# A vision block on one core: the placement of tokens moves from the mix into the next attention

## The edit

The float16 copy is made with a second exponential in the first 16 steps and in every fourth step after them (37 steps of 100, 40 before). Slots and tile experts of image b leave the mix and are made in twelve pieces at steps 12 to 30 of attention b+1, on a chain of their own. The first part of the first normalisation stands among products 14 to 18. TensorE and ScalarE turn and copy the first keys ahead of the last token sum, and the last tokens are turned after step 1 of the attention. The steps at which expert groups and further keys are handled shift by one or two. All loops over images are written out.

```diff
     def twice(g):
-        return g % 5 in (1, 3)
+        return g < 16 or g % 4 == 1
...
-    TURN_STEPS = (15, 33, 51, 70)
+    TURN_STEPS = (17, 35, 53, 71)
...
-    LATE_TURN = {2: 1, 10: 2, 12: 3}
-    KEYS_AT = {8: 4, 15: 8}
+    LATE_TURN = {3: 1, 9: 2, 10: 3}
+    KEYS_AT = {8: 4, 16: 8}
+    HIGH_AT = {1: 1, 7: 2}
...
# TensorE, in each attention
+                    if g == 1:
+                        turn_tokens(b, NCP - 1)
                     if g in LATE_TURN:
                         turn(b, LATE_TURN[g])
...
# TensorE, at the end of the mix
                 if tok:
                     turn_tokens(t, NCP - 2)
-                    token_sums(t, NCP - 1)
+                    token_sums(t, NCP - 1, range(0, KT - 1))
                     turn(t, 0)
-                    turn_tokens(t, NCP - 1)
+                    token_sums(t, NCP - 1, range(KT - 1, KT))
...
# TensorE; the same in the other engines
-            with pe.Fori(0, B - 1) as b:
+            for b in range(0, B - 1):
                 attention(b, True)
                 mix(b, True, True)
...
# ScalarE, at the end of the mix
                 if tok:
-                    sums_out(t, NCP - 1)
                     high_parts(t, 0)
                     keys_out(t, 0)
+                    sums_out(t, NCP - 1)
...
# ScalarE, in the attention
-                high_parts(b, 1)
...
-                    if g == 7:
-                        high_parts(b, 2)
+                    if g in HIGH_AT:
+                        high_parts(b, HIGH_AT[g])
...
# VectorE
+            PLACE = {12: place_shift, 13: place_tiles, 14: place_ends, 15: place_record, 17: place_late,
+                     19: place_rows, 21: place_mine, 22: place_slots, 24: place_experts, 26: place_onehot,
+                     28: lambda b: place_bias(0), 30: place_table}
...
-                pieces = {4: (residual, second_center), 6: (second_norm,), 13: (choose,), 15: (place_record, place_counts),
-                          16: (place_tiles, place_slots), 17: (place_experts,)}
+                pieces = {4: (residual, second_center), 6: (second_norm,), 13: (choose,), 17: (place_counts,)}
...
-                    if n == 17:
+                    if n == 14:
                         add_bias(t, 0)
-                    if n == 18 and post:
-
-                        dve.wait_ge(s_rl, b + 1)
-                    if n in (18, 19):
-                        norm_step(t, 0, 2 * (n - 18), tokc.link)
-                        norm_step(t, 0, 2 * (n - 18) + 1, tokc.link)
+                        if post:
+
+                            dve.wait_ge(s_rl, b + 1)
+                    if 14 <= n < 18:
+                        norm_step(t, 0, n - 14, tokc.link)
+                    if n == 18:
+                        low_parts(t, 0)
...
                 if tok:
                     for c in range(NCP):
                         products(t, c, then)
-                    low_parts(t, 0)
                     tokc.ends()
...
# VectorE, in the attention
                 add_bias(b, 2)
                 add_bias(b, 3)
-                low_parts(b, 1)
                 for g in range(STEPS):
...
+                    if g == 1:
+                        low_parts(b, 1)
                     if 2 <= g < 6:
                         norm_step(b, 2, g - 2, normc.link)
-                    if g == 8:
+                    if g == 7:
                         low_parts(b, 2)
+                    if b and g in PLACE:
+                        PLACE[g](b - 1)
```

More of the change, by code:

```diff
@@ L315, in vit_block_kernel @@
         s_dp = sem("vector_post_chain")
+        s_dq = sem("vector_place_chain")
         s_df = sem("vector_expert_chain")
@@ L436, in _ @@
             write_rows(0)
-            with sp.Fori(1, B - 1) as b:
+            for b in range(1, B - 1):
                 sp.wait_ge(s_scat, b * (16 * NT))
@@ L548, in _ @@
             load_image(0)
-            with pool.Fori(0, B - 1) as b:
+            for b in range(0, B - 1):
                 next_image(b)
@@ L590, in tap_logits, with token_sums @@
                                      start=True, stop=True).then_inc(s_z2, 1)
-            def token_sums(t, c):
+            def token_sums(t, c, kts=range(KT)):
                 if c == 0:
                     pe.wait_ge(s_h1, t * NCP + NCP)
-                else:
+                elif kts[0] == 0:
                     pe.wait_ge(s_sum, t * NCP + c)
-                for kt in range(KT):
+                for kt in kts:
                     n = c * KT + kt
@@ L640, in turn_records @@
                 if r == 0:
-                    pe.wait_ge(s_ej, FROM + i)
+                    pe.wait_ge(s_ej, 2 * i + (1 if p == 0 else 2))
                     settle(pe)
@@ L848, in _ @@
             mix(B - 1, True, False)
-            with pe.Fori(0, 3) as p:
+            for p in range(0, 3):
                 last_experts(p)
@@ L1010, in _ @@
             mix(-1, False, True)
-            with act.Fori(0, B - 1) as b:
+            for b in range(0, B - 1):
                 attention(b, True)
@@ L1016, in _ @@
             mix(B - 1, True, False)
-            with act.Fori(0, 3) as p:
+            for p in range(0, 3):
                 last_experts(p)
@@ L1025, in _ @@
             normc = Chain(dve, s_dn, s_settled, 34)
-            postc = Chain(dve, s_dp, s_settled, 59)
+            postc = Chain(dve, s_dp, s_settled, 29)
+            placec = Chain(dve, s_dq, s_settled, 29)
             expc = Chain(dve, s_df, s_settled, 16)
@@ L1030, in over @@
                 return v.unsqueeze(2).broadcast_to([P, k or v.shape[1], n])
-            for start, v in ((s_slot, FROM), (s_el, FROM), (s_ej, FROM), (f_o, FROM2)):
+            for start, v in ((s_slot, FROM), (s_el, FROM), (s_ej, FROM2), (f_o, FROM2)):
                 dve.sem_inc(start, v)
@@ L1220, in _ @@
             ones = em[:, 5, :]
[L1223 to L1231, removed]
             def place_counts(b):
@@ L1245, in place_counts, with place_shift @@
                                              pre[:, :, 0:NT].rearrange("p e t -> p t e"), ALU.add))
+            def place_shift(b):
+                link = placec.link
+                link(nc.vector.tensor_copy(fbias[:, :, 0:HT], fbias[:, :, FT:LT]))
+                nc.vector.tensor_copy(ej[:, 0:HT], ej[:, FT:LT]).then_inc(s_ej, 1)
+                dve.wait_ge(s_ej, 2 * b + 3)
             def place_tiles(b):
-                link = postc.link
+                link = placec.link
                 link(nc.vector.tensor_copy(n, pre[:, :, NT]))
@@ L1252, in place_tiles, with place_ends @@
                 link(nc.vector.tensor_copy(tiles, emi[:, :]))
+            def place_ends(b):
+                link = placec.link
                 link(nc.vector.memset(ones, 1.0))
@@ L1256, in place_tiles, with place_record, place_late @@
                 link(nc.vector.tensor_scalar(first, first, float(P), -1.0, ALU.mult, ALU.add))
-            def place_slots(b):
-                link = postc.link
+            def place_record(b):
+                link = placec.link
+                esum = st[:, 10, :]
+                dve.wait_ge(s_lex, b + 1)
+                link(nc.vector.tensor_reduce(esum, lex[:, :, :], AX_X, ALU.add))
+                link(nc.vector.reciprocal(rec[:, :, COL_P], esum))
+                link(nc.vector.tensor_copy(rec[:, :, COL_ID], idf[:, :]))
+                link(nc.vector.tensor_scalar(idf[:, :], idf[:, :], float(N), None, ALU.add))
+            def place_late(b):
+                link = placec.link
                 link(nc.vector.tensor_tensor(pen[:, :, :], cnt[:, :, :],
@@ L1263, in place_slots, with place_rows @@
                                              ALU.is_gt, ALU.mult))
+            def place_rows(b):
+                link = placec.link
                 link(nc.vector.tensor_tensor(cnt[:, :, :], cnt[:, :, :],
@@ L1266, in place_slots, with place_mine @@
                 link(nc.vector.tensor_tensor(cnt[:, :, :], cnt[:, :, :], pen[:, :, :], ALU.add))
+            def place_mine(b):
+                link = placec.link
                 link(nc.vector.tensor_tensor(cnt[:, :, :], cnt[:, :, :], hot[:, :, :], ALU.mult))
                 link(nc.vector.tensor_reduce(slotf[:, :], cnt[:, :, :], AX_X, ALU.add))
+            def place_slots(b):
+                link = placec.link
                 link(nc.vector.tensor_tensor(slotf[:, :], slotf[:, :], pastend[:, :], ALU.add))
@@ L1277, in place_experts, with place_onehot, place_bias, place_table @@
                 link(nc.vector.tensor_reduce(ejf[:, :], ehot[:, :, :], AX_X, ALU.add))
+            def place_onehot(b):
+                link = placec.link
                 link(nc.vector.tensor_scalar(ejf[:, :], ejf[:, :], float(E - 1), None, ALU.min))
                 link(nc.vector.tensor_tensor(ehot[:, :, :], eidx[:, :, :], over(ejf[:, :], E), ALU.is_equal))
[L1281 to L1286, removed]
-                nc.vector.tensor_copy(ej[:, HT:LT], ejf[:, :]).then_inc(s_ej, 1)
```

(26 more changed lines are left out.)

## The computation

```python
def reference(x, ...):                       # x: (16, 64, 56, 56)
    t = _unfold3x3(x)                        # 3136 tokens an image, 576 values
    h1 = relu(einsum('bld,dc->blc', t, W1) + b1)
    s = sigmoid(einsum('blc,cd->bld', h1, W2) + b2)
    h = einsum('bld,dc->blc', t * s, W3) + b3
    h = concatenate([cls_tok, h], axis=1)    # N = 3137 tokens, D = 64
    y = _layernorm(h)
    h = h + softmax(y @ y.T / sqrt(64)) @ y
    z = _layernorm(h)
    # mixture of 8 experts, top 1, with a capacity over all 16 images:
    idx = argmax(softmax(z @ gate_w + gate_b)); prb = its probability
    pos = running count of tokens of the same expert - 1; kept = pos < C
    hmid = relu(buf @ w1 + b1); ybuf = hmid @ w2 + b2
    return h + nan_to_num(ybuf[idx, pos] * (prb * kept))
```

## The kernel as it stood

| what | value |
| --- | --- |
| time, median of 3 runs | 4560.43 us (4539.02 to 4574.32) |
| profiled execution, its time | 4553.27 us |
| its span | 4551.2 us |
| busy: TensorE, VectorE, ScalarE, GpSimd | 84%, 77%, 64%, 28% |
| chain that ended last: TensorE, VectorE, issue, ScalarE | 58%, 20%, 11%, 8% |
| mean granted TensorE clock | 0.918 |

### One profiled run, no edit

How to read it: one execution, slowest core, us unless ns; L and a number is a source line. 1 busy time by engine, 2 the same in 40 slices (tenths; PEclk the granted TensorE clock), 3 DMA queues, 4 the chain that set the end, 5 groups by cost and what they waited for, 6 DMA issues and landing times.

```text
span 4551.2 us, 86609 instructions
## 1 busy us (share of the span) xinstructions
PE 3829.3 (84%) x26016; PEld 2348.1 (52%) x26017; DVE 3485.0 (77%) x5710; ACT 2905.8 (64%) x5965; POOL 1279.9 (28%) x1066
## 2 busy tenths in 40 slices
PE   3896979979697897979979797897979979797966
PEld 1553636546364554636546364554636546363646
DVE  3887878778787887868778787887868788787872
ACT  1775848667484765838667484765838567584843
POOL 1023231223313223231223313223231223323135
PEclk9998989989898998979989899998979989898975
DMA  4202012020200212002020200202002020200001
GB/s 78 34 23 44 18 28 43 23 45 27 50 20 23 45 28 44 21 25 42 19 39 24 43 20 19 41 24 35 19 19 41 19 35 23 42 18 17 13 20 28
DMA packets 175535, 139.13 MB, mean 31 GB/s; under 512 B 78704, under 2 KB 153660, under 8 KB 175033
## 3 DMA queue, kind: packets, MB, share of 16 engines
q0 software_dynamic: 44560, 79.86, 9.8%
q1 hardware_dynamic: 130472, 53.08, 4.8%
HBM read 91.60 MB, written 60.40 MB: 33 GB/s over the span
## 4 chain that ended last, share of the span: by engine, by line
PE 58%; DVE 20%; issue 11%; ACT 8%; SPq 1%; DVEq 1%; POOL 1%; DMA 0%; ACTq 0%; POOLq 0%
PE ps L730 18%; PE ps L695 17%; PE ps L574 5%; PE ps L672 4%; PE ps L660 3%; PE ps L588 3%; PE ps L603 3%; DVE att L1338 3%; ACT att L979 2%; PE ps L750 2%; ACT th L874 2%; DVE att L1340 2%; DVE st L1095 1%; SPq L385 1%; DVE st L1109 1%
## 5 line engine op out<-in xcount | busy, mean ns | idle before, releaser
L1340 DVE TENSOR_TENSOR att<-att 128x785 f16<-128x785 f32 x1600 | 1555.8, 977 | 248.2 <-ACT att L979 173.3
L979 ACT ACTIVATE att<-ps 128x785 f32<-128x785 f32 x1600 | 1316.7, 828 | 184.4 <-DVE att L1340 89.6
L730 PE MATMUL ps<-att,v 128*128 128x393 f16 (+1 forms) x6400 | 1339.5, 331 | 90.2 <-DVE att L1340 74.8
L535 POOL DMA_INDIRECT out_dram<-fo,fidx x560 | 675.6, 1206 | 2192.5 <-DVE fo L1380 2038.8
L695 PE MATMUL ps<-kA 128*128 128x393 f16 (+1 forms) x3200 | 1073.3, 335 | 99.1 <-issue 53.0
L695 PE MATMUL ps<-kB,kA 128*128 128x393 f16 (+1 forms) x3200 | 1075.0, 336 | 0.0
L730 PEld LDWEIGHTS ps<-att,v 128*128 128x128 f16 x6400 | 577.7, 98 | 526.0 <-DVE att L1340 152.4
L1338 DVE CAST att<-att 128x785 f16<-128x785 f32 x960 | 561.8, 585 | 167.4 <-ACT att L979 96.8
L976 ACT ACTIVATE att<-ps 128x785 f16<-128x785 f32 x640 | 531.3, 830 | 204.5 <-PE ps L695 199.1
L523 POOL DMA_INDIRECT expert_records<-rec,slot x400 | 437.8, 1095 | 443.1 <-DVE slot L1270 326.0
L695 PEld LDWEIGHTS ps<-kA 128*128 128x128 f16 x3200 | 315.9, 99 | 352.2 <-issue 71.5
(11 more groups left out here) (193 smaller groups left out, 3705.8 us busy)
## 6 DMA issues: line engine op xcount, KB each, us to landing
frec<-expert_records SPq DMA_DIRECT2D x70, 528.0 KB, 3.9
xpa<-in_x_dram POOLq DMA_DIRECT2D x32, 784.0 KB, 12.1
xpb<-in_x_dram POOLq DMA_DIRECT2D x32, 784.0 KB, 19.6
out_dram<-rec SPq DMA_DIRECT2D x16, 768.0 KB
out_dram<-fo,fidx POOLq DMA_INDIRECT x560
expert_records<-rec,slot POOLq DMA_INDIRECT x400
expert_records<-fillrec POOLq DMA_DIRECT2D x1, 2112.0 KB, 17.5
flat<-in_L_ffn_w_dram SPq DMA_DIRECT2D x2, 512.0 KB
```

Source lines behind the costliest of these rows:

```text
L535: nc.gpsimd.indirect_dma_start(out_rows, bass.IndirectOffsetOnAxis(fidx[:, r, t:t + 1].bitcast(U32), 0), fo[:, r, D * t:D * t + D], None, ...
L730: last = nc.tensor.matmul(dst, v3[:, m, 0:2 * D], part[:, k % HR, off:off + n], start=m == 0 and part is eh, stop=m == NT - 1 and part is el)
L979: nc.scalar.activation(e32[:, g % ER, :], pair(2 * (g % 2)), ACT.Exp, scale=float(D) ** -0.5, accum_out=rs[:, m, u:u + 1]).then_inc(s_exp, 1)
L1340: nc.vector.tensor_tensor(el[:, g % HR, :], e32[:, g % ER, :], eh[:, g % HR, :], ALU.subtract).then_inc(s_el, 1)
```

## On the chip

Change in run time: -6.5%.

The changed kernel took 4264.0 us (median of 4 runs, 4257.85 to 4275.09) against 4560.3 us: a ratio of 0.9352, 95% interval 0.9326 to 0.9379, 296 us less. The profiled execution has a span of 4256.1 us.

A forecast was written before the change was run, and what follows sets the result against it. No engine was taken to be full at the border, TensorE to set the attention's pace. Some 20 us gained, minus 8, 4 to 5 and 1 to 2, net about 7 an image, 105 over fifteen borders: 4450 us, range 4370 to 4545.

The forecast's parts named there:

- The border: Between two images: products end 9.5 us earlier, first exponential follows in about 4 us instead of 14.6; attention begins some 20 us earlier.
- The written-out loops I count as nothing: Loops over images written out: claimed to bring nothing beyond the early start of the attention.
- What the attention gives back: Losses in the attention per image: 8 us for double steps, 4 to 5 for casts and placement, 1 to 2 later.
- The first sixteen double steps: Attention's start, ScalarE: sixteen twice-made exponentials at 1.9 us plus 7 us of copies, 37 us against about 30: minus 8.
- the casts and the placement in steps 16 to 30: Attention: eleven casts at 585 ns and some 8 us of placement load VectorE above TensorE's pace: minus 4 to 5 us.
- denser casts: Later attention: three in four steps are cast and meet each group's nine finishing steps: minus 1 to 2 us.
- The strongest way to the other side: VectorE bounds the whole attention (TensorE's 87 us become 95), first steps stall for buffers; all gain and 3 us more lost, 4600 us.

## Afterwards

### Why the prediction was wrong

The forecast was 105 us less, 4450 us with a range of 4370 to 4545; measured were 296 us less, 4264 us. The forecast of the border between two images was nearly exact. It failed in what it took off again for the attention, 13 us an image where it was 6, and in one term that it left out, the loops, worth 8 us an image. As a mean over fifteen passes the image got 19.9 us shorter, and 7 were forecast.

**What made the kernel faster.** Three parts were measured, each alone. The main cause is that work left the border between two images, where the next attention waited for VectorE: with the placement put back into the mix alone the changed kernel took 4373.5 us, 104 us more on a common base, and with the old order of normalisation, keys and last tokens alone 4335.6 us, 65 us more. Together that is 169 us, if the two add up; they were not put back together, but on the common base the changed kernel is 175 us faster than the old one with its loops written out. Writing the loops out brought 120 us to the kernel before, which then took 4444.0 us. The sum is 289 of 296 us. The schedule and the loops are not independent, though. With its loops put back and nothing else the changed kernel took 4591.7 us, 0.6% more than the kernel before on the same chip, for a reason given below; with that reason taken away it took 4331.9 us.

**The border: right.** The products after the choice were to end 9.5 us earlier, by the durations of the placement; it was 10.8 us. The first exponential was to follow them in about 4 us instead of 14.6; it was 3.5 us. Twenty us were foretold and 22 came, of which 2.8 belong to the loops (0.4 ahead of the last product, 2.4 behind it).

**"The written-out loops I count as nothing": wrong, the first step that failed.** They were worth 8 us a pass in the old schedule: with the loops of the kernel before written out and nothing else it took 4444.0 us instead of about 4560. The hint stood in the trace before: where the loop turns, VectorE waits 2.3 us and TensorE 3.9 us for "issue", and the last attention, which the loop does not hold, starts its first scores 0.32 us after the keys instead of 3.9:

```profile
4203.19 0.49 PE L695 MATMUL ps<-kA 128*128 128x393 f16 x1 [0.32 <-ACT kB L896]
```

The larger part, 4.5 us, was spread over the attention, and this too could be read: the last attention took 174.6 us, those in the loop 178.0 to 180.6. There is no jump in an attention. What the loop's body has more is register operations, some 10700 of the span's 86609 instructions, which the profile does not count as busy; on VectorE alone the trace lists 4944 of them, 198 us in all. That they slow the steps is the likely reading; no run took them away and left the loop.

**What the attention gives back: wrong, the second step, about as large.** The first sixteen double steps were to cost 8 us, the casts and the placement in steps 16 to 30 another 4 to 5, denser casts 1 to 2: 13 to 14 us an image. With loops written out in both kernels the attention grew from 173.8 to 179.9 us, 6 us, and as the loops gave 4.5 us there, the traces before and after show 1.6 us. The terms:

- The double step was mis-sized, by adding durations that overlap. One float32 exponential is listed with 0.83 us, its read of the accumulator with 0.2, the float16 one with 0.83, together 1.87 us. But their starts in the trace of the changed kernel, 2134.38, 2135.10, 2135.80 and 2135.90, are 0.72, 0.70 and 0.10 us apart: 1.52 us for a double step. Sixteen make 24 us and not 30, beside 6 to 7 us of copies, and the seventeenth float32 exponential starts 32.2 us after the first (median over the images), where it started after 31.4 before, and after 30.3 with the loops written out. Even this small growth is not the pattern's. With the old pattern put back alone it starts after 34.8 us. So the double steps win 2.6 us where the prediction took 8 off, and the casts that they leave to the later steps cost as much again: the attention is as long either way (180.1 and 179.9 us), and the kernel took 4237.3 us, at most 1% better. The Trainium skill says under "ScalarE: Activation LUTs", "What ACT_TABLE_LOAD costs", that ACTIVATEs back to back overlap by about 93 ns; the trace here has 0.11 to 0.12 us.
- The placement in the attention cost 1.4 us, not 4 to 5: with it back in the mix the attention took 178.5 us, with it inside 179.9. TensorE's pace and VectorE's load were set against each other for fifteen steps alone, and the lag was taken to stay. It did not: in VectorE's subtraction of step 32 the kernel with the placement inside is 3.4 us behind the one without (63.4 and 60.0 us after the first exponential), at step 40 1.4 us (75.9 and 74.5), and at the end as much. VectorE has slack behind the placement and uses it up: in the long stretch behind it was idle 14 of 87 us before, and now 8 of 117.
- The earlier start of the attention moved the second normalisation into it: with the old order of the border the attention took 177.2 us, 2.7 less. The prediction named no such term. Some 2 us of the 6 stay without a cause; the shifted steps of expert groups and keys were not tried by themselves.

**The clock: not in the sum at all.** The stretch from the attention to the choice holds the same work in all passes, and its length follows the granted TensorE clock: in the changed kernel 49.2 us in the pass with a clock of 1.00, 50.9 us in those with 0.93 and 54.2 us in those with 0.87. In the pass of the table it grew from 52.0 us (loops written out, 0.93) to 54.2 us (0.87), as a mean over fifteen passes from 51.5 to 52.8. Of the 12 us an image that the schedule brings with the loops written out (263.5 to 251.4), 19.2 are won at the border, 5.8 lost in the attention and 1.3 in this stretch.

**The strongest way to the other side** was that VectorE becomes the bound through the attention and takes all of the gain. It nearly fills: 109 of 117 us in the last two thirds, with TensorE at 115.5. But another wait was closer. The records of the experts are now written in the attention, and their load goes out 0.6 us ahead of the next image's. With loops put back it went out 1.5 us behind, and TensorE waited 248 us in all at step 53. When the image was made to wait for the records, the looped kernel fell from 4591.7 to 4331.9 us. So the written-out loops, worth 120 us in the old schedule, are worth some 74 us in the new one, and beyond that keep the two transfers in the good order.

### What to carry to other kernels

Size a row of short instructions by the distance of their starts in the timeline, not by the sum of their durations, and look for "issue" gaps where a loop turns: what a loop costs is not in the busy shares. When work is moved, look at which transfers its end releases: two queues released by the same event stand in a race, and one wait that fixed their order took some 250 us off the looped kernel here (what it costs where the order is right already was not measured). Before a stretch is explained by the instructions in it, look at the clock it was granted: the same work took 49.2 us at 1.00 and 54.2 us at 0.87. A part of a change may be worth nothing until another part is there, so each is best measured with the rest in place and with the rest away.

### What the runs showed of the hardware

The load of the expert records landed 3.9 us after its issue, as a median of the run before. Issued 1.5 us behind the image, in the looped kernel, it let TensorE go on 26.7 us after its issue, when the last of the image's packets had landed too. This is a stretch of 12 us in the middle of it (2413 to 2425 us), in the view of the DMA queues (packets, MB, share of 16 engines; q0 is the image's queue, q1 that of the records):

```profile
q0 software_dynamic: 469, 1.66, 89.1%
q1 hardware_dynamic: 453, 0.24, 17.4%
```

The two queues move nearly as many packets, and the image's are the large ones. Issued ahead of the image, in the changed kernel, all 1040 packets of the records ran within 2.5 us; here they took 23.7 us, from 2403.0 to 2426.8. The Trainium skill, "DMA: Bandwidth & Descriptors", "Queues, rings and completion order", says that each DMA engine takes turns between the queues that have work, one packet at a time. By that rule each of an engine's 65 record packets waits for one of the image's, which took 0.36 us each (89.1% of 12 us over 29 packets of an engine): an estimate of 24 us. The trace agrees, 23.7 us.

In the stall the granted TensorE clock was 0.73 over 32 us, with TensorE 15.1 us busy. The clock records know two levels, 0.5 and 1 of the full 2.4 GHz, and in the pass of image 8 the lower one (1.2 GHz) fills 34 us before, 26 of them at the border, and 20.5 us in the changed kernel, 14 of them between attention and choice and 3 at the border. So less waiting at the border gave clock back there, and in this pass some of it was lost again earlier in the mix, none of which a sum of durations had in it.
